# Four pairs of expert rows in flight, and another order of the second layer's products

### What is the reference?

```
x1 = x + cumulative_attention(norm(x)) + shared_mlp(norm(x)) + routed(norm(x))
   # routed: 8 experts, 2 per token;  w_down(silu(x wg) * (x wu)), weighted, summed
xn = norm(x1)
# second block, attention with latents:
c_q  = norm(xn W_d_q + b);   q = c_q W_u_q + b          # 16 heads of 16
c_kv = xn W_d_kv + b;        k, v = norm(c_kv) W_u_kv + b
y  = softmax(causal(q k^T / 4)) v                        # with the row maxima taken out
# second block, MLP with 4-bit weights, 2048 wide:
x2 = x1 + y W_o + b + w_down(gelu(xn w_gate) * (xn w_up))
```

### What was edited?

Two things change; the arithmetic is the same.

**Rows in flight.** Four buffers take the expert rows in place of two. The two new ones lie in `xh`, a tile that is idle between the first block's group 2 and the second block's first normalisation. The load of pair `pp` waits for pair `pp - 4` to be transposed, and the second block's write to `xh` (`ln_hi`) waits once for the last transpose that reads from it.

**The order of the products.** On TensorE `gate1(2)` and `up1(2)` each move one place ahead, before `up_k(b0)` and `up_v(b0)`; `gate1(6)` moves before `turn_max(b0)`, `down1(5)` before `up_k(b1)`; the last two banks of `probs` move before `down1(7)` for `b0` and before `down1(13)` for `b1`. ScalarE's `gelu(2)` moves before `k_first`, VectorE's `tile1(2)` before `bias_v`.

```
+FLIGHT = 4
...
+        def rows_in(pp):
+            return (rows_xh, rows_late)[pp % FLIGHT // 2][:, 2 * (pp % 2):2 * (pp % 2) + pair_tiles(pp), :]
...
                 if pp == 0:
+                    sp.wait_ge(s_gu, T0 * (G - 1))
+                if pp == 2:
                     sp.wait_ge(s_q, 2 * G)
-                if pp >= 2:
-                    sp.wait_ge(s_tx, pp - 1)
...
+                if pp >= FLIGHT:
+                    sp.wait_ge(s_tx, pp - FLIGHT + 1)
+                sp.dma_start(rows_in(pp), pair_rows(xs_d[h], pp)).then_inc(s_xs[pp % FLIGHT], 16)
...
                 if q == 0:
                     rows_load(2)
+                    rows_load(3)
+                    rows_load(4)
                 turned = turned_in(q)
-                if turned is not None and turned + 2 < HALVES * PAIRS:
-                    rows_load(turned + 2)
+                if turned is not None and turned + FLIGHT < HALVES * PAIRS:
+                    rows_load(turned + FLIGHT)
...
                 down1(0)
+                gate1(2)
                 up_k(b0)
-                gate1(2)
+                up1(2)
                 up_v(b0)
-                up1(2)
                 down1(1)
...
+                gate1(6)
                 turn_max(b0)
-                gate1(6)
                 up_q(b1)
                 up1(6)
+                down1(5)
                 up_k(b1)
-                down1(5)
                 gate1(7)
...
                 values(b0, 1)
+                probs(b0, 10, 11)
                 down1(7)
-                probs(b0, 10, 11)
                 values(b0, 2)
...
             def ln_hi(n):
                 a.wait_ge(s_xn, n - G + 1)
+                if n == G:
+                    a.wait_ge(s_tx, HALVES * PAIRS - 2)
...
                 q_second(b0)
+                gelu(2)
                 k_first(b0)
                 k_second(b0)
-                gelu(2)
...
                 k_third(b0)
+                tile1(2)
                 bias_v(b0)
-                tile1(2)
```

More of the change, by code:

```diff
@@ L262, in transformer_blocks @@
         s_disp = [sem(f"rows_out{i}") for i in range(2)]
-        s_xs = [sem(f"rows_in{i}") for i in range(2)]
+        s_xs = [sem(f"rows_in{i}") for i in range(FLIGHT)]
         s_tx, s_xth, s_xtl = map(sem, ("rows_turned", "rows_hi", "rows_split"))
@@ L374, in transformer_blocks, with rows_in @@
         xs_d, ys_d = (xs0, xs1), (ys0, ys1)
-        rows_in = late[:, 4 * D:8 * D].rearrange("p (b d) -> p b d", d=D)
+        rows_late = late[:, 4 * D:8 * D].rearrange("p (b d) -> p b d", d=D)
+        rows_xh = xh[:, :, :].rearrange("p k t -> p (k t)").bitcast(F32).rearrange("p (b d) -> p b d", d=D)
+        def rows_in(pp):
+            return (rows_xh, rows_late)[pp % FLIGHT // 2][:, 2 * (pp % 2):2 * (pp % 2) + pair_tiles(pp), :]
         rows_out = act[:, :, :].rearrange("p a (b d) -> p (a b) d", d=D)
@@ L781, in turn_rows @@
             def turn_rows(pp):
-                pe.wait_ge(s_xs[pp % 2], 16 * (pp // 2 + 1))
+                pe.wait_ge(s_xs[pp % FLIGHT], 16 * (pp // FLIGHT + 1))
                 if pp:
@@ L789, in turn_rows @@
                         mm = pe.transpose(ring[2][:, t * D + k * P:t * D + (k + 1) * P],
-                                          rows_in[:, 2 * (pp % 2) + t, k * P:(k + 1) * P], identf[:, :])
+                                          rows_in(pp)[:, t, k * P:(k + 1) * P], identf[:, :])
                 mm.then_inc(s_tx, 1)
@@ L1209, in _ @@
                 values(b1, 1)
+                probs(b1, 10, 11)
                 down1(13)
-                probs(b1, 10, 11)
                 values(b1, 2)
```

### What did one profiled run look like?

One profiled execution on the slowest core, in us unless ns is written; L12 is line 12 of the kernel. 1 busy time (PEld: TensorE's weight loads), 2 busy tenths in 40 slices (PEclk: granted clock), 3 DMA queues, 4 the chain that ended last, 5 costly groups with the idle time before them and its releaser, 6 DMA issues.

```text
span 756.4 us, 13255 instructions
## 1 busy us (share of the span) xinstructions
PE 672.7 (89%) x4656; PEld 539.0 (71%) x4656; DVE 515.6 (68%) x964; ACT 395.8 (52%) x694; POOL 356.5 (47%) x299
## 2 busy tenths in 40 slices
PE   5898898789979799899999899989989998998996
PEld 4676676678878677677677677677767777777774
DVE  6889779447747758584866677585848486567645
ACT  3654324246545564653854472665465385438273
POOL 1326585735675634361646253263526263325352
PEclk9999899899999999999999999999999999999999
DMA  8336836478776667030014011003303000302100
GB/s 313 123 117 221 304 126 208 169 223 259 254 246 236 228 220 233 2 85 2 1 63 120 15 46 40 2 2 118 78 2 85 2 1 29 81 5 54 31 2 29
DMA packets 66805, 82.76 MB, mean 109 GB/s; under 512 B 7091, under 2 KB 50355, under 8 KB 66739
## 3 DMA queue, kind: packets, MB, share of 16 engines
q1 hardware_dynamic: 63156, 73.39, 30.5%
q0 software_dynamic: 3072, 8.39, 3.6%
q10 hardware_dynamic: 512, 0.13, 0.1%
HBM read 40.34 MB, written 28.84 MB: 91 GB/s over the span
## 4 chain that ended last, share of the span: by engine, by line
PE 56%; DVE 15%; ACT 12%; issue 11%; POOL 4%; another core or an unknown queue 1%; ACTq 1%; DMA 1%; POOLq 0%; DVEq 0%
PE acc L648 4%; PE acc L650 4%; PE acc L649 4%; PE ring L985 2%; PE pm L648 2%; PE pv L648 2%; PE pm L650 2%; PE pm L649 2%; DVE hf L2136 2%; PE pv L650 2%; PE pv L649 2%; PE ring L1015 2%; PE ring L648 2%; POOL xs L1622 2%; PE ring L650 2%
## 5 line engine op out<-in xcount | busy, mean ns | idle before, releaser
L1584 POOL TENSOR_TENSOR hl<-hf,hh 128x512 fp32r<-128x512 f32 (+1 forms) x76 | 99.8, 1314 | 236.9 <-ACT hh L1267 236.9
L1267 ACT ACTIVATE hh<-hf 128x512 fp32r<-128x512 f32 (+1 forms) x76 | 47.7, 629 | 84.4 <-DVE hf L2136 65.0
L648 PE MATMUL acc<-hh,wh 128*128 128x512 f32 (+1 forms) x168 | 71.0, 423 | 9.0 <-POOL hl L1584 9.0
L2200 DVE TENSOR_REDUCE mx<-ring 128x2 f32<-128x512 f32 (+1 forms) x96 | 61.6, 682 | 9.1 <-PE ring L987 9.1
L2136 DVE TENSOR_TENSOR hf<-hf,pv 128x512 f32<-128x512 f32 x64 | 43.6, 681 | 34.1 <-PE pv L650 29.1
L650 PE MATMUL acc<-hl,wh 128*128 128x512 f32 (+1 forms) x168 | 66.8, 398 | 0.0
L649 PE MATMUL acc<-hh,wl 128*128 128x512 f32 (+1 forms) x168 | 66.7, 397 | 0.0
L1456 ACT ACTIVATE hf<-pm 128x512 f32<-128x512 f32 x56 | 33.3, 595 | 51.8 <-PE pm L650 49.2
L1723 POOL TENSOR_TENSOR pl<-act,ph 128x512 f16<-128x512 f32 x32 | 41.7, 1302 | 39.7 <-ACT ph L1479 36.8
L648 PE MATMUL pv<-xh,wh 128*128 128x512 f32 x128 | 53.6, 418 | 1.5 <-DVE hf L2136 1.5
L650 PE MATMUL pv<-xl,wh 128*128 128x512 f32 x128 | 50.5, 395 | 0.0
(11 more groups left out here) (290 smaller groups left out, 2098.7 us busy)
## 6 DMA issues: line engine op xcount, KB each, us to landing
w4s<-w4hl SPq DMA_DIRECT2D x16, 512.0 KB
ws<-qs SPq DMA_DIRECT2D x12, 512.0 KB, 5.2
qT<-qp SPq DMA_DIRECT2D x96, 64.0 KB
kT<-kp SPq DMA_DIRECT2D x96, 64.0 KB
xs<-yg SPq DMA_DIRECT2D x2, 2944.0 KB, 12.3
late<-xs SPq DMA_DIRECT2D x22, 256.0 KB
ys<-act SPq DMA_DIRECT2D x22, 256.0 KB
stage<-w SPq DMA_DIRECT2D x8, 608.0 KB, 4.5
```

The source lines that it names most:

```text
L648: pe.matmul(o, w_hi, x_hi, start=first, stop=False, skip_group_check=True)
L1267: a.activation(h_parts(n)[0][0:rows, :], hf[0:rows, n % 2, :], ACT.Copy).then_inc(s_hh, 1)
L1584: return pool.tensor_tensor(dst, src, hi.bitcast(F32), ALU.subtract)
L2200: v.tensor_reduce(mx[:, i, h0:h0 + nh], ring[j % 2][:, :].rearrange("p (n k) -> p n k", n=nh), AX.X, ALU.max).then_inc(s_mx, 1)
```

### How long did it take before?

| | |
|---|---|
| time, median of 3 runs | 760.56 us (760.1 to 760.9) |
| the profiled execution's own time | 758.23 us |
| its span, first to last instruction | 756.4 us |
| PE busy | 672.7 us, 89% |
| DVE / ACT / POOL busy | 515.6 / 395.8 / 356.5 us |
| moved by transfers | 82.76 MB, mean 109 GB/s |

### Did it help?

The edit saved 1.7% of the run time.

The changed kernel takes 747.21 us (median, 745.64 to 750.09) against 760.33 before; the ratio is 0.9826, with an interval of 0.9806 to 0.9846. It was forecast at 747.9. The sum came out, its terms did not: the rows in flight gave nothing where 4.0 was expected, and the order of the products gave 13 to 15 where 8.7 was expected.

A forecast was written before the change was run, and what follows sets the result against it. PE was taken to bound the kernel, busy 672.7 of 756.4 us, so only its 84 us of standing still could be won. Terms 4.0 + 2.1 + 4.9 + 1.7 = 12.7 took 760.56 to 747.9 us, range 743.8 to 752.8.

The forecast's parts named there:

- Part A: Expert stage, four pairs of rows in flight: loads issued earlier end the waits of `turn_rows`; 4.0 us faster, bounds 0 to 7.2.
- The 2.18 stall: PE standing at 222.86 in the expert stage; if the same late load caused it, another 2.2 us won, 7.2 in all.
- Rival (a): Expert-row loads are bound by rate, not lead; the waits of `turn_rows` stay, more in flight gives 0: 751.9 us; chance 0.16.
- rival (d): Expert stage: stores fall behind the loads, 15.2 us slower over 22 pairs, 767.1 us; chance 0.03.
- Place 1: Two products between `up_q` and `up_k(b0)` cover four waits: 3.3 us less 1.2 for a late last-group copy, 2.1 faster.
- Place 2: `gate1(6)` before `turn_max(b0)`, `down1(5)` before `up_k(b1)`: covers the maxima's waits, exponentials come earlier; 4.9 us faster, bounds 0 to 4.9.
- rival (c): At maxima and last values, exponentials keep their times and waits move to the next product; reorderings give 0: 754.5 us; chance 0.08.
- Place 3: Last two banks of `probs` before `down1(7)` and `down1(13)`: exponentials up to 0.38 us earlier, 0.34 in five places; 1.7 us faster.

### Why was the prediction right, and where it was wrong?

- **Part A: wrong.** The failed step is "the load used at 217.94 was issued at 208.25, so even 9.7 us of lead fell 1.2 us short". It took an "issue" wait of an instruction that also waits for a load as a wait for the load. What PE waited for was a register read just ahead of it: with fixed numbers the waits are gone, with 17.3 us of lead they are not. The 2.18 stall, which the upper bound took for the same late load, is no wait for one either (4.00 with the longer lead); what it waits for stays open. 4.0 was forecast, 0 measured. The prediction's own sign of being wrong, an expert stage that does not shorten, came. Rival (a) has the same 0 by another mechanism, loads bound by rate, and that is not it: with half the lead only three loads were late. The slower rival (d) did not come; the stores stayed off the path.
- **Place 1: mechanism right, size low.** The four waits went and `up_v` kept its 0.45, as said. The step that failed is that only the last group's copy is late, by 1.2, from one landing of 2.9. With place 1 alone three groups waited, 1.1 in all; with the whole change the weight loads waited 0.3 and 0.4 in two groups and the matmuls not at all. The landings differ, some 2.4 and 3.3. 2.1 forecast, 2.8 to 6.2 measured; where the rest comes from was not found.
- **Place 2: mechanism right, size low.** The wait of `turn_max` went, and the exponentials came earlier, against rival (c). The step that failed is that the chain to `up_k(b1)` "stays as long": it fell from 5.36 to 4.29 in the second group, and the four waits at its end from 3.2 to 1.4 in all. 4.9 + 1.8 = 6.7, measured 6.5. Why ScalarE issues its two transfers in 1.17 there and not in 2.25 was not tried.
- **Place 3: mechanism right, size wrong.** The step that failed is that 0.38 "is all" by which `normalize` can come earlier. VectorE's instruction before it halved, from 1.46 to 0.68, once it started ahead of GpSimd's. 1.7 forecast, 4.0 to 8.1 measured.
- **The sum.** 12.7 forecast, 13.1 by the medians. That is 4 too much for A and 5 to 7 too little for the order. That they nearly cancelled, and the time came out at 747.2 for 747.9, is luck.

The Trainium skill, "SBUF — State Buffer", section on SBUF's two separate sides, says that VectorE and GpSimd share one pair of ports, which the instruction that starts first holds to its end. The trace agrees: whichever of the two started first kept its length (1.17 or 0.68), the other took 1.55 or 1.46. A full wait to the end and then its own length would give it 1.69 or 1.60, so this holds to 0.14 us. Had this rule been held against VectorE's 1.46 us, place 3 would have been sized at about 0.8 more per first sequence, an estimate from 1.46 - 0.68.

### What carries over to other kernels?

An idle time with "issue" as its releaser need not be a late transfer: look in the engine's order for instructions without a row of their own, such as a register read, before crediting the wait to what the next instruction also waits for. When two kernels differ in the lead of a transfer and a wait keeps its place and length, the transfer was not its cause. And before pricing a reordering by one wait, look whether an instruction on the chain is longer than its like elsewhere: the reordering may shorten it too.

### What was not expected of the hardware?

A read of one number into a TensorE register took 0.61 to 0.66 us, in a row of 23, with PE idle. The Trainium skill, "DMA: Bandwidth & Descriptors", section on latency and other measured facts, gives about 600 ns as the floor of such a read, and the trace agrees. In the expert stage PE's waits for single reads were up to 1.2 us, beyond the 1.0 us of matmuls just ahead. If a read runs beside these matmuls, it took up to some 2.2 us there, an estimate from the two. Why a single read takes so much longer at some tiles was not tried.
